# Second group norm: statistics taken per chunk inside the layer norm, application shared by two engines, loads moved

## The chip, the cores and the metric

One core of a Trainium2 chip. The metric is the device time of one execution in microseconds (us); the time given is the median of the runs shown. Engines are called as in the profile: PE (TensorE, matrix products), PEld (its weight load), DVE (VectorE), ACT (ScalarE), POOL (GpSimd), SP (SyncE, which here only issues DMAs).

## What is computed

Four layers on an image `x` of 2 x 128 x 64 x 64 in fp32. Only this part matters here: the end of layer 0 and the start of layer 1.

```python
def _gn(v, G=32, eps=1e-5):             # groups of 4 channels
    g = v.reshape(B_, G, C_ // G, H_, W_)
    m = jnp.mean(g, axis=(2, 3, 4), keepdims=True)
    s = jnp.var(g, axis=(2, 3, 4), keepdims=True)
    return ((g - m) / jnp.sqrt(s + eps)).reshape(v.shape)
...
        y = (y - mu) / jnp.sqrt(var + EPS) * ln_g + ln_b     # end of _L0_conv_ref: layer norm over channels
...
    x = x + _L0_conv_ref(_gn(x), ...)
    x = x + _L1_conv_ref(_gn(x), ...)   # starts with qkv = einsum('oc,bchw->bohw', w_qkv, x)
```

## The kernel before

Channels lie on the 128 partitions. `X` and `Y` are two tiles of 128 x 8192 that stay on the chip: two images (B = 2) of L = 4096 pixels, in chunks of CH = 512 columns, so NCH = 8 chunks to an image and 16 in all. `X` is the residual, `Y` the input or output of a stage.

The program is a row of stages. A stage is a `Block`: each engine has its own instruction list in it, engines wait for one another only through semaphores, and after the block all engines meet at a barrier that clears the semaphores (`Stage.block`, seen in the trace as waits on L68 and L70). So nothing of one stage runs beside another.

The stages that the change touches, in order:

1. The neighbourhood attention writes its output to `Y`. The last instruction is an ACT write at L502.
2. `norm_into_residual`: a block of its own, in which SP loads gain and bias (L847, L848) and waits for them; then `layer_norm_channels` with `affine`. In it, for each chunk, PE subtracts the channel mean by a product (`centre`, L746); ACT squares the result (L792) and writes it to `Y` (L793); PE sums the squares (`variance`, L754, 4 products of 128 columns). After a group of GC = 4 chunks ACT takes the root (L784) and DVE makes reciprocal rows (L805, L807, L809). PE spreads the rows over the channels (`spread`, L764), at the earliest LAG = 6 chunks behind. DVE multiplies by gain and reciprocal (L817), waits for that, and adds bias and residual into `X` (L820). DVE makes the reciprocal rows of a group only after it has scaled all chunks of the group before, since they are in this order in its list. PE's list is centre(c+2), variance(c), spread(c-6), so a spread that waits holds up the later centres. Three PSUM buffers stand behind each product.
3. `load_and_group_norm(first=False)`: DVE takes the statistics of the 16 chunks of `X` (`bn_stats`, L142), combines them per image (`bn_aggr`, L145), and forms moments; PE averages them over the group's channels (L130); ACT takes the root (L123); DVE forms the reciprocal (L159) and applies mean and reciprocal to `Y`, one instruction for each image (L162). SP and POOL have nothing to do. The branches on `first` are not taken by this call; the first group norm is inside the attention stage (L631 to L651).
4. `conv_attention`, first block (the K/V block): SP loads the weights in one queue, `wqkv` first (L887), then eight more (L895). PE waits for `wqkv`, turns it (L909), and computes keys and values for each chunk (L904, L905); behind chunk 3 it waits for the turned weights and for `beta_done`, and multiplies them (L917). `beta_done` comes from POOL, which waits until all eight other loads have landed and scales one of them (L945). ACT and DVE copy keys and values out of PSUM (L926, L938); DVE first clears the images' margins (L933, L935).
5. `conv_attention`, second block: the attention itself, from PE's L987 on.

Of the kernel before, what the change touches and what calls it, by code (L numbers as in the profile page):

```python
# [15 lines left out]
ALU = mybir.AluOpType  # L16
# [73 lines left out]
def load_and_group_norm(nc, T, first):  # L90

    X, Y = T["X"], T["Y"]
    with ExitStack() as ctx:
        sb, pb = allocator(nc, ctx, "_0" if first else "_1")
        stats = sb("gn_stats", [128, B, NCH, 6])
        mv = sb("gn_mv", [128, B, 2])
        mom = sb("gn_mom", [128, B, 2])
        grp = sb("gn_grp", [128, B, 2])
        var = sb("gn_var", [128, B])
        rstd = sb("gn_rstd", [128, B])  # L100
        ps = pb("gn_ps", [128, CH])
        S = Stage(nc, ctx, [("x_loaded", B * NCH // 2), "const_loaded", "stats_done", "aggr_done", "sq_done", "mom_done",
                            "grp_in_psum", "grp_done", "gvar_a", "gvar_b", "sd_done", "rstd_done"])
        with S.block() as block:
            @block.sync
            def _(e):
                if first:
                    for b in range(B):
                        for c in range(NCH // 2):
                            e.dma_start(X[:, b * L + c * 1024:b * L + (c + 1) * 1024],  # L110
                                        T["x"][b, :, c * 1024:(c + 1) * 1024]).then_inc(S["x_loaded"][b * NCH // 2 + c], 16)
                    for piece in S["x_loaded"]:
                        e.wait_ge(piece, 16)

            @block.scalar
            def _(e):
                if first:
                    loads = [(T["ident"], T["c_ident"]), (T["gmat"], T["c_gmat"]), (T["eps"], T["c_eps"])]
                    for dst, src in loads:
                        e.dma_start(dst[:, :], src).then_inc(S["const_loaded"], 16)  # L120
                    e.wait_ge(S["const_loaded"], 16 * len(loads))
                e.wait_ge(S["gvar_b"], 1)
                e.activation(var[:, :], var[:, :], ACT.Sqrt, bias=T["eps"][:, 0:1]).then_inc(S["sd_done"], 1)  # L123

            @block.tensor
            def _(e):
                if first:
                    e.wait_ge(S["const_loaded"], 48)
                e.wait_ge(S["mom_done"], 1)
                e.matmul(ps[:, 0:2 * B], T["gmat"][:, :], mom[:, :, :].rearrange("p b m -> p (b m)"),  # L130
                         start=True, stop=True).then_inc(S["grp_in_psum"], 1)

            @block.vector
            def _(e):
                if first:
                    e.wait_ge(S["const_loaded"], 48)
# [24 lines left out]
                for b in range(B):  # L161
                    e.tensor_scalar(Y[:, b * L:(b + 1) * L], X[:, b * L:(b + 1) * L], grp[:, b, 0:1],  # L162
                                    rstd[:, b:b + 1], ALU.subtract, ALU.mult)
# [542 lines left out]
def layer_norm_channels(nc, T, src, dst, tag, affine=None, beside=None):  # L706
# [8 lines left out]
    with ExitStack() as ctx:  # L715
# [9 lines left out]
                 "rows_high", "rows_done", "r_in_psum", "scaled", "z_done"]  # L725
# [1845 lines left out]
```

## Time and profile before

| | us |
|---|---|
| median of the runs | 3167.96 (3166.44 to 3173.08) |
| the profiled execution | 3164.15 |
| its span, first to last instruction | 3162.4 |
| attention stage, ends at | 555.1 |
| block for gain and bias | 556.2 to PE's start of the layer norm at 559.5 |
| layer norm | to 608.5 |
| group norm | 609.3 to 626.5 |
| K/V block | 627.3 to 662.7 |

Over the whole span PE is busy 91%, DVE 61%, ACT 45%, POOL 34%. Those shares are means over stages that have different limits; the touched stretch, 555 to 663, is 3.4% of the span. Times in a timeline are microseconds from the start of the span. A timeline row is: start, duration, engine, line, operation, output and inputs by their names (buffer numbers left out), count of merged instructions, and in brackets the idle time of the engine before it and what ended that.

### The profile page before, as it was taken

What the parts mean: (1) busy time and instruction counts of PE and PEld (TensorE: products, weight loads), DVE (VectorE), ACT (ScalarE), POOL (GpSimd) and SP (SyncE); (2) the same over time, 40 slices, a digit from 0 to 9 for tenths busy, and PEclk for the clock granted to TensorE, in tenths of its full rate; (3) what the DMA queues carried; (4) which work ended last, traced back from release to release, by engine and by line L of the source; (5) the groups of instructions that cost most, each with busy time, mean ns of one, the idle gap of its engine ahead of it and who ended that gap; (6) DMA issues with size and microseconds to landing.
All of it is one profiled execution on the core that took longest, in us unless ns stands there. A gap on an engine that the chain in (4) does not pass through costs nothing. (4 is left out here: it accounts for less than half of the span.)

```text
span 3162.4 us, 61588 instructions
## 1 busy us (share of the span) xinstructions
PE 2886.2 (91%) x23047; PEld 2268.1 (72%) x23047; DVE 1931.8 (61%) x3810; ACT 1436.7 (45%) x3075; POOL 1081.1 (34%) x1115
## 2 busy tenths in 40 slices
PE   5889999499976789999999999999779998999699
PEld 4667777234432559999999999899568887887455
DVE  5555567558844436666666666665457766775465
ACT  2545555221134225555555555554446675666200
POOL 3444444059914035555555555554100000000000
PEclk9999999699988799999999999999879999999699
DMA  7979784000003333444344443442200000000000
GB/s 165 176 171 181 159 182 113 6 9 1 1 3 117 127 75 80 87 84 88 80 86 88 83 89 79 87 88 54 64 7 1 1 1 1 1 1 1 8 24 30
DMA packets 419407, 213.43 MB, mean 67 GB/s; under 512 B 326260, under 2 KB 398604, under 8 KB 417324
## 3 DMA queue, kind: packets, MB, share of 16 engines
q1 hardware_dynamic: 401248, 199.32, 28.8%
q10 hardware_dynamic: 17868, 10.19, 1.7%
q8 instruction: 187, 3.06, 0.4%
q14 instruction: 104, 0.85, 0.1%
HBM read 177.82 MB, written 52.89 MB: 73 GB/s over the span
## 5 line engine op out<-in xcount | busy, mean ns | idle before, releaser
L1754 DVE TENSOR_TENSOR sl_vl_slot<-sl_psV_slot,sl_vh_slot 128x512 fp32r<-128x512 f32 x1024 | 635.7, 683 | 381.3 <-ACT sl_vh_slot L1736 379.4
L1736 ACT ACTIVATE sl_vh_slot<-sl_psV_slot 128x512 fp32r<-128x512 f32 x1024 | 529.6, 604 | 512.0 <-PE sl_psV_slot L1691 511.2
L1709 PE MATMUL sl_psY_slot<-sl_vl_slot,sp_Mh_sp 64*128 64x512 f32 x2048 | 430.8, 389 | 0.8 <-DVE sl_vl_slot L1754 0.3
L1709 PE MATMUL sl_psY_slot<-sl_vh_slot,sp_Mh_sp 64*128 64x512 f32 x2048 | 428.2, 386 | 0.0
L1709 PE MATMUL sl_psY_slot<-sl_vh_slot,sp_Ml_sp 64*128 64x512 f32 x2048 | 428.1, 386 | 0.0
L1667 POOL TENSOR_TENSOR sl_fl_slot<-sl_f_slot,sl_fh_slot 128x512 fp32r<-128x512 f32 x256 | 337.0, 1317 | 20.5
L1665 POOL CAST sl_fh_slot<-sl_f_slot 128x512 fp32r<-128x512 f32 x256 | 167.0, 652 | 450.9 <-PE sl_psV_slot L1691 449.5
L2150 DVE TENSOR_TENSOR ca_ptl_ca<-ca_psT_ca,ca_pth_ca 128x512 fp32r<-128x512 f32 (+1 forms) x272 | 183.8, 676 | 169.1 <-ACT ca_pth_ca L2087 169.1
L2087 ACT ACTIVATE ca_pth_ca<-ca_psT_ca 128x512 fp32r<-128x512 f32 (+1 forms) x272 | 159.0, 585 | 183.4 <-PE ca_psO_ca L87 180.1
L1709 PEld LDWEIGHTS sl_psY_slot<-sl_vl_slot,sp_Mh_sp 64*128 64x128 f32 x2048 | 221.0, 184 | 29.2 <-issue 12.8
L1709 PEld LDWEIGHTS sl_psY_slot<-sl_vh_slot,sp_Mh_sp 64*128 64x128 f32 x2048 | 220.9, 184 | 16.2
L1709 PEld LDWEIGHTS sl_psY_slot<-sl_vh_slot,sp_Ml_sp 64*128 64x128 f32 x2048 | 221.1, 184 | 15.5
L1691 PE MATMUL sl_psV_slot<-sl_fl_slot,sl_uh_slot 64*128 64x512 f32 x1024 | 215.1, 388 | 10.3 <-POOL sl_fl_slot L1667 10.2
L1691 PE MATMUL sl_psV_slot<-sl_fh_slot,sl_ul_slot 64*128 64x512 f32 x1024 | 214.8, 388 | 0.0
L1691 PE MATMUL sl_psV_slot<-sl_fh_slot,sl_uh_slot 64*128 64x512 f32 x1024 | 214.8, 388 | 0.0
L694 POOL TENSOR_TENSOR na_s_na<-na_s_na,na_nmax_na 128x400 f32<-128x400 f32 x128 | 109.4, 854 | 257.6 <-DVE na_nmax_na L574 239.9
L85 PE MATMUL ca_psO_ca<-ca_ptl_ca,ca_vh_ca 128*128 128x256 f32 (+1 forms) x546 | 176.9, 324 | 0.4 <-DVE ca_ptl_ca L2150 0.4
L2013 PE MATMUL ca_psT_ca<-ident,ca_s_ca 128*128 128x128 f32 x768 | 145.4, 276 | 29.8 <-DVE ca_ptl_ca L2150 14.9
L364 PE MATMUL na_psO_na<-na_v_na,na_pt_na 100*64 100x129 f32 x2048 | 141.9, 280 | 24.4 <-issue 24.4
L86 PE MATMUL ca_psO_ca<-ca_pth_ca,ca_vl_ca 128*128 128x256 f32 (+1 forms) x546 | 154.3, 283 | 0.0
L87 PE MATMUL ca_psO_ca<-ca_pth_ca,ca_vh_ca 128*128 128x256 f32 (+1 forms) x546 | 154.2, 282 | 0.0
L2078 ACT ACTIVATE ca_s_ca<-ca_s_ca,ca_nm_ca 128x512 f32<-128x512 f32 (+3 forms) x216 | 144.6, 670 | 20.3 <-DVE ca_nm_ca L2139 20.3
(396 smaller groups left out, 6142.6 us busy)
## 6 DMA issues: line engine op xcount, KB each, us to landing
sl_f_slot<-filt_hat SPq DMA_DIRECT2D x1024, 64.0 KB, 2.2
na_v_na<-na_windows SPq DMA_DIRECT2D x128, 390.0 KB
na_windows<-na_values SPq DMA_DIRECT2D x160, 113.8 KB, 7.3
na_values<-na_vo_na ACTq DMA_DIRECT2D x32, 260.0 KB, 9.0
u_hat<-fw_o_fwd SPq DMA_DIRECT2D x8, 1024.0 KB, 3.8
sl_u_slot<-u_hat SPq DMA_DIRECT2D x128, 64.0 KB, 2.2
y_hat<-sl_y_slot SPq DMA_DIRECT2D x128, 64.0 KB, 1.8
X<-in_x SPq DMA_DIRECT2D x8, 512.0 KB, 7.8
```

The lines of the kernel that those rows point to most:

```text
L85: e.matmul(out, lh, rl, start=start, stop=False)
L86: e.matmul(out, ll, rh, start=False, stop=False)
L87: return e.matmul(out, lh, rh, start=False, stop=stop)
L1665: e.tensor_copy(high, raw).then_inc(S["f_high"], 1)
L1667: e.tensor_tensor(low, raw, high, ALU.subtract).then_inc(S["f_split"], 1)
L1691: mm = e.matmul(psV[(first + par) % NPV][:, :], u_in[u % 4][pu][rows, b, :], f_in[n % NFI][pf][rows, :], start=(x == 0), stop=(x == 2))
L1709: mm = e.matmul(psY[half][:, :], left[pl][rows, :], right[pr][rows], start=kc == 0 and k == 0 and x == 0 and z == 0, stop=kc == KC - 1 and ...
L1736: e.activation(v_out(0, n, q), bank(4 * n + q), ACT.Copy).then_inc(S["v_high"], 1)
L1754: e.tensor_tensor(v_out(1, n, q), bank(m), v_out(0, n, q), ALU.subtract).then_inc(S["v_split"], 1)
L2013: tr = e.transpose(psT[g % 2][:, at:at + 128], row(P, t, (2 * m + j) * 128, 128), T["ident"][:, :])
L2087: e.activation(pt[g % 2][0][:, 0:n], psT[g % 2][:, 0:n], ACT.Copy).then_inc(S["p_high"], 1)
L2150: e.tensor_tensor(pt[g % 2][1][:, 0:n], psT[g % 2][:, 0:n], pt[g % 2][0][:, 0:n], ALU.subtract).then_inc(S["p_low"], 1)
```

## The change

- The block that loads gain and bias is dropped; the two loads are issued by SP in the layer norm's own block, and DVE waits for both at the head of its list (`gain_loaded`).
- In the layer norm with `affine`, DVE waits for its write to `X` and takes `bn_stats` of the chunk at once. The tile for the statistics is allocated outside both stages.
- `group_norm` starts with `bn_aggr`. After the reciprocal DVE forms `shift` = -mean x reciprocal, applies the norm to all of image 0 and to the second half of image 1; ACT applies it to the first half of image 1 in two pieces of 1024 columns.
- SP loads `wqkv` in the group norm's block and waits for it there; the K/V block no longer loads it or waits for it.

```diff
-def load_and_group_norm(nc, T, first):
+def group_norm(nc, T, stats, weights, weights_src):
...
             @block.sync
             def _(e):
-                if first:
...
+                e.dma_start(weights, weights_src).then_inc(S["next_loaded"], 16)
+                e.wait_ge(S["next_loaded"], 16)
...
+            @block.scalar
+            def _(e):
+                e.wait_ge(S["gvar_b"], 1)
+                e.activation(var[:, :], var[:, :], ACT.Sqrt, bias=T["eps"][:, 0:1]).then_inc(S["sd_done"], 1)
+                e.wait_ge(S["shift_done"], 1)
+                for at in (L, L + HALF // 2):
+                    e.activation(Y[:, at:at + HALF // 2], X[:, at:at + HALF // 2], ACT.Identity, bias=shift[:, 1:2], scale=rstd[:, 1:2])
+
             @block.vector
             def _(e):
-                if first:
-                    e.wait_ge(S["const_loaded"], 48)
-                for b in range(B):
-                    for c in range(NCH):
-                        if first and c % 2 == 0:
-                            e.wait_ge(S["x_loaded"][(b * NCH + c) // 2], 16)
-                        at = b * L + c * CH
-                        e.bn_stats(stats[:, b, c, :], X[:, at:at + CH]).then_inc(S["stats_done"], 1)
-                e.wait_ge(S["stats_done"], B * NCH)
                 for b in range(B):
                     e.bn_aggr(mv[:, b, :], stats[:, b, :, :].rearrange("p c s -> p (c s)")).then_inc(S["aggr_done"], 1)
...
                 e.wait_ge(S["rstd_done"], 1)
-                for b in range(B):
-                    e.tensor_scalar(Y[:, b * L:(b + 1) * L], X[:, b * L:(b + 1) * L], grp[:, b, 0:1],
-                                    rstd[:, b:b + 1], ALU.subtract, ALU.mult)
+                e.scalar_tensor_tensor(shift[:, :], grp[:, :, 0], -1.0, rstd[:, :], ALU.mult, ALU.mult).then_inc(S["shift_done"], 1)
+                e.tensor_scalar(Y[:, 0:L], X[:, 0:L], grp[:, 0, 0:1], rstd[:, 0:1], ALU.subtract, ALU.mult)
+                e.tensor_scalar(Y[:, L + HALF:2 * L], X[:, L + HALF:2 * L], grp[:, 1, 0:1], rstd[:, 1:2], ALU.subtract, ALU.mult)
...
         with S.block() as block:
+            if affine:
+                @block.sync
+                def _(e):
+                    for dst, src in zip(affine, (T["ln_g"], T["ln_b"])):
+                        e.dma_start(dst[:, :], src.unsqueeze(1)).then_inc(S["gain_loaded"], 16)
+
...
                             .then_inc(S["z_done"], 1)
+                        e.wait_ge(S["z_done"], c + 1)
+                        e.bn_stats(stats[:, c // NCH, c % NCH, :], x).then_inc(S["stats_taken"], 1)
...
+                if affine:
+                    e.wait_ge(S["gain_loaded"], 32)
...
-        S = Stage(nc, ctx, ["ln_loaded"])
-        with S.block() as block:
-            @block.sync
-            def _(e):
-                e.dma_start(gain[:, :], T["ln_g"].unsqueeze(1)).then_inc(S["ln_loaded"], 16)
-                e.dma_start(bias[:, :], T["ln_b"].unsqueeze(1)).then_inc(S["ln_loaded"], 16)
-                e.wait_ge(S["ln_loaded"], 32)
-        layer_norm_channels(nc, T, T["Y"], None, "l0", affine=(gain, bias))
+        layer_norm_channels(nc, T, T["Y"], None, "l0", affine=(gain, bias), stats=stats)
...
-                    e.dma_start(wqkv[:, :, :], T["c3_wqkv"]).then_inc(P["qkv_loaded"], 16)
...
-                    e.wait_ge(P["qkv_loaded"], 16)
```

## Rows read from the trace of the kernel before

**Rows 1.** Busy time of each engine in three stretches: layer norm, group norm, K/V block.

```profile
556.00:609.00 53.00, 36.67 (x224) 19.09 (x224) 29.40 (x44) 19.42 (x37) 0.00 (x0) 0.76 0.00 0
609.00:627.00 18.00, 0.59 (x2) 0.50 (x2) 15.98 (x27) 0.29 (x1) 0.00 (x0) 0.50 0.00 0
627.00:663.00 36.00, 30.26 (x73) 13.78 (x73) 12.75 (x33) 10.09 (x17) 4.25 (x15) 0.89 0.13 30
```

**Rows 2.** Timeline from the attention's end to the layer norm's start.

```profile
554.66 0.47 ACT L502 ACTIVATE Y<-na_psP_na,na_b_na 128x256 f32<-128x256 f32 x1 [0.79 <-PE na_psP_na L388]
...
556.20 0.38 SPq L847 DMA_DIRECT2D ln_g_l<-in_ln_g  x1
...
559.53 4.57 PE L746 MATMUL ln_psC_l<-Y,centre 128*128 128x512 f32 x6 [4.91 <-PEq L70]
```

**Rows 3.** Timeline of the group norm behind its statistics.

```profile
618.93 0.60 DVE L145 BATCH_NORM_AGGREGATE gn_mv<-gn_stats 128x2 f32<-128x48 f32 x2
...
621.60 0.17 DVE L159 RECIPROCAL gn_rstd<-gn_var 128x2 f32<-128x2 f32 x1 [0.36 <-ACT gn_var L123]
621.80 4.73 DVE L162 TENSOR_SCALAR Y<-X,gn_grp,gn_rstd 128x4096 f32<-128x4096 f32 x2
```

**Rows 4.** Timeline of the K/V block up to the product of the turned weights.

```profile
627.29 0.33 SPq L887 DMA_DIRECT2D c_wqkv_c<-in_c_wqkv  x1
...
631.52 0.90 PE L909 MATMUL c_psw_c3p<-ident,c_wqkv_c 128*128 128x128 f32 x3 [10.88 <-DMA c_wqkv_c<-in_c_wqkv]
...
637.12 1.25 POOL L945 TENSOR_SCALAR c_wker_c3p<-c_wker_c3p,c_beta_c3p 128x384 f32<-128x384 f32 x1 [93.50 <-DMA c_hspread_c3p<-in_c_hspread]
...
640.35 0.83 PE L917 MATMUL c_pseff_c3p<-c_wker_c3p,c_wturned_c3p 128*128 128x128 f32 x6
```

**Rows 5.** Timeline of the layer norm: DVE's first chunk, group changes, last chunk.

```profile
573.56 0.75 DVE L817 SCALAR_TENSOR_TENSOR ln_zg_l<-Y,ln_g_l,ln_psR_l 128x512 f32<-128x512 f32 x1 [2.20 <-PE ln_psR_l L764]
574.35 0.75 DVE L820 SCALAR_TENSOR_TENSOR X<-ln_zg_l,ln_b_l,X 128x512 f32<-128x512 f32 x1
...
575.42 0.75 DVE L817 SCALAR_TENSOR_TENSOR ln_zg_l<-Y,ln_g_l,ln_psR_l 128x512 f32<-128x512 f32 x1 [0.32 <-PE ln_psR_l L764]
...
580.59 0.95 DVE L805 RECIPROCAL ln_rstd_l<-ln_sd_l 128x128 f32<-128x128 f32 x1
...
582.24 0.66 PE L764 MATMUL ln_psR_l<-ln_rows_l,pick_row 128*128 128x128 f32 x4 [1.87 <-DVE ln_rows_l L809]
...
582.94 0.75 DVE L817 SCALAR_TENSOR_TENSOR ln_zg_l<-Y,ln_g_l,ln_psR_l 128x512 f32<-128x512 f32 x1 [0.76 <-PE ln_psR_l L764]
...
591.54 0.95 DVE L805 RECIPROCAL ln_rstd_l<-ln_sd_l 128x128 f32<-128x128 f32 x1
...
599.86 0.95 DVE L805 RECIPROCAL ln_rstd_l<-ln_sd_l 128x128 f32<-128x128 f32 x1
...
602.66 0.75 DVE L817 SCALAR_TENSOR_TENSOR ln_zg_l<-Y,ln_g_l,ln_psR_l 128x512 f32<-128x512 f32 x1 [1.21 <-PE ln_psR_l L764]
...
607.78 0.75 DVE L820 SCALAR_TENSOR_TENSOR X<-ln_zg_l,ln_b_l,X 128x512 f32<-128x512 f32 x1
```

**Rows 6.** PE's busy time and granted clock in slices of 0.5 us.

```profile
583.50:584.00 0.50, 0.50 (x5) 0.14 (x8) 0.47 (x2) 0.00 (x0) 0.00 (x0) 0.56 0.00 0
...
586.50:587.00 0.50, 0.50 (x2) 0.00 (x0) 0.50 (x1) 0.00 (x0) 0.00 (x0) 0.53 0.00 0
```

**Rows 7.** Groups by line: the statistics.

```profile
L142 DVE BATCH_NORM_STATS2 gn_stats<-X 128x6 f32<-128x512 f32 x16 | 9.6, 677 | 0.8 <-PEq L70 0.8
```

**Rows 8.** One line each: a norm applied by DVE, ACT on 1024 columns.

```profile
L651 DVE TENSOR_SCALAR Y<-X,gn_grp_na,gn_rstd_na x4: 807/808/812, 26.5 to 28.6; 128x1024 f32<-128x1024 f32 x4
...
L1353 ACT ACTIVATE sp_Mh_sp<-mx_both_sp 128x1024 fp32r<-128x1024 f32 x4 | 4.2, 1058 | 19.4 <-POOL mx_both_sp L1335 19.4
```

**Rows 9.** Sqrt's table load in the first stage, and Identity behind it.

```profile
L515 ACT ACT_TABLE_LOAD x1: 1283/1283/1283, 24.6 to 24.6; - x1
...
L452 ACT ACTIVATE na_K_na<-na_psKV_na,na_b_na x26: 687/687/690, 35.5 to 422.7; 128x512 f32<-128x512 f32 x26
```

More of the change, by code:

```diff
@@ L87, in product @@
     return e.matmul(out, lh, rh, start=False, stop=stop)
-def load_and_group_norm(nc, T, first):
+def group_norm(nc, T, stats, weights, weights_src):
     X, Y = T["X"], T["Y"]
     with ExitStack() as ctx:
[L94 to L100, printed above, removed]
+        sb, pb = allocator(nc, ctx, "_1")
+        mv, mom, grp = (sb("gn_" + n, [128, B, 2]) for n in ("mv", "mom", "grp"))
+        var, rstd, shift = (sb("gn_" + n, [128, B]) for n in ("var", "rstd", "shift"))
         ps = pb("gn_ps", [128, CH])
-        S = Stage(nc, ctx, [("x_loaded", B * NCH // 2), "const_loaded", "stats_done", "aggr_done", "sq_done", "mom_done",
-                            "grp_in_psum", "grp_done", "gvar_a", "gvar_b", "sd_done", "rstd_done"])
+        S = Stage(nc, ctx, ["next_loaded", "aggr_done", "sq_done", "mom_done", "grp_in_psum", "grp_done", "gvar_a", "gvar_b",
+                            "sd_done", "rstd_done", "shift_done"])
+        HALF = L // 2
         with S.block() as block:
@@ L106, in _ @@
             def _(e):
-                if first:
-                    for b in range(B):
[L109 to L115, printed above, removed]
-            def _(e):
-                if first:
[L118 to L123, printed above, removed]
+                e.dma_start(weights, weights_src).then_inc(S["next_loaded"], 16)
+                e.wait_ge(S["next_loaded"], 16)
             @block.tensor
             def _(e):
-                if first:
-                    e.wait_ge(S["const_loaded"], 48)
                 e.wait_ge(S["mom_done"], 1)
@@ L703, in _, with layer_norm_channels @@
                         mask_queries(g + NQ)
-def layer_norm_channels(nc, T, src, dst, tag, affine=None, beside=None):
+def layer_norm_channels(nc, T, src, dst, tag, affine=None, beside=None, stats=None):
     X = T["X"]
@@ L725, in layer_norm_channels @@
                  "rows_high", "rows_done", "r_in_psum", "scaled", "z_done"]
+        if affine:
+            names += ["gain_loaded", "stats_taken"]
         S = Stage(nc, ctx, names + beside.names if beside else names)
@@ L835, in _, with norm_into_residual @@
                     beside.low(e, 1, 1)
-def norm_into_residual(nc, T):
+def norm_into_residual(nc, T, stats):
     with ExitStack() as ctx:
@@ L842, in norm_into_residual, with conv_attention @@
         gain, bias = sb("ln_g", [128, 1]), sb("ln_b", [128, 1])
-        S = Stage(nc, ctx, ["ln_loaded"])
-        with S.block() as block:
-            @block.sync
-            def _(e):
-                e.dma_start(gain[:, :], T["ln_g"].unsqueeze(1)).then_inc(S["ln_loaded"], 16)
-                e.dma_start(bias[:, :], T["ln_b"].unsqueeze(1)).then_inc(S["ln_loaded"], 16)
-                e.wait_ge(S["ln_loaded"], 32)
-        layer_norm_channels(nc, T, T["Y"], None, "l0", affine=(gain, bias))
-def conv_attention(nc, T):
+        layer_norm_channels(nc, T, T["Y"], None, "l0", affine=(gain, bias), stats=stats)
+def conv_attention(nc, T, wqkv):
     X, Y = T["X"], T["Y"]
@@ L865, in conv_attention @@
         Kp, Vp = sb("c3_K", [128, B * PW, PW]), sb("c3_V", [128, B * PW, PW])
-        wqkv = sb("c3_wqkv", [128, 3, 128])
         wproj, effective, alpha_ident = sb("c3_wproj", [128, 128]), sb("c3_eff", [128, 128]), sb("c3_aident", [128, 128])
@@ L881, in conv_attention @@
             ps_w, ps_eff = pbi("c3_psw", [128, 3, 128]), pbi("c3_pseff", [128, 128])
-            P = Stage(nc, inner, ["c3_loaded", "qkv_loaded", "beta_done", "w_turned", "w_turned_copied", "eff_in_psum",
+            P = Stage(nc, inner, ["c3_loaded", "beta_done", "w_turned", "w_turned_copied", "eff_in_psum",
                                   "k_in_psum3", "v_in_psum3", "k_out3", "v_out3"])
@@ L2412, in build_program @@
             neighbourhood_attention(nc, T)
-            norm_into_residual(nc, T)
-            load_and_group_norm(nc, T, False)
-            conv_attention(nc, T)
+            with nc.sbuf_tensor("gn_stats_1", [128, B, NCH, 6], F32) as stats, nc.sbuf_tensor("c3_wqkv", [128, 3, 128], F32) as wqkv:
+                norm_into_residual(nc, T, stats)
+                group_norm(nc, T, stats, wqkv[:, :, :], T["c3_wqkv"])
+                conv_attention(nc, T, wqkv)
             layer_norm_channels(nc, T, X, into(Y), "la")
```

4 lines of the change are left out of this document (1 added, 3 removed).

## The prediction

> **What bounds the kernel now.** The page says that TensorE (PE) is busy 91% of the span, but the change touches some 108 us of 3162, so I read that stretch by itself: first the busy times of its three stages, then the timeline inside each, then the clock in slices of half a microsecond. PE is busy 36.7 of 53 us in the layer norm, 0.6 of 18 in the group norm and 30.3 of 36 in the first block of the convolution attention (below: the K/V block) [rows 1]. No one engine bounds all three: the layer norm alternates between PE and VectorE (DVE), the group norm is DVE alone, the K/V block is PE alone once its weights are there. Between them stand barriers at which all engines meet, so the time of each stage adds to the span and nothing overlaps across them. What is shortened in a stage is gained in full, unless that stage's next-latest wait takes it.
>
> **Part 1: the block for gain and bias goes.** ACT ends the attention stage at 554.66 + 0.47 = 555.13, SP issues the first load at 556.20, and PE starts the layer norm at 559.53 [rows 2]. Without the block PE starts one barrier after 555.13. A barrier costs 0.76 (the group norm's end at 621.80 + 4.73 = 626.53 to SP's issue at 627.29) to 1.07 (555.13 to 556.20) [rows 2, 3, 4]; I take 0.9, so PE starts at 556.0 and 3.5 us go (3.3 to 3.6). The two loads are now issued inside the layer norm, and DVE's whole program is queued behind its new wait for them. They take the 3.3 us that now lie between 556.20 and PE's start, while DVE's first row is at 573.56 - 559.53 = 14.0 us after PE's start, and the reciprocal ahead of it some 10: hidden, at no cost; without that cover it would be 3.3.
>
> **Part 2: the start's clock.** PE has been idle in both cases, about 4.9 us now and about 1.5 us then. The nearest row is an idle time of 1.87 us ahead of 582.24 [rows 5], after which the granted clock fell to 0.5 at 583.5 and came back only in the slice that begins at 586.5 [rows 6]: some 3.4 us at 1.2 GHz, worth half of that, 1.7, where PE bounds. So I take the start to be as slow as now, gain 0; if the clock holds, it is 1.7 more.
>
> **Part 3: the statistics move into the layer norm.** One bn_stats takes 0.677 by itself, but sixteen back to back take 9.62, from 609.31 to bn_aggr at 618.93, so 0.60 each [rows 3, 7]. In the layer norm a chunk costs DVE 0.79 to the dependent second operation (573.56 to 574.35) and 0.75 more, while the next chunk begins 1.86 after the first, because PE is late [rows 5]: DVE has 0.3 us free per chunk. With statistics a chunk is 0.78 + 0.78 + 0.60 = 2.16 us: the two dependent operations, each waiting for the one before it on the same engine, and the independent step to the next chunk. That is more than PE's 1.86, so DVE becomes the bound inside the groups of four chunks. Its new schedule, in the present trace's times: first chunk 573.56, four chunks of 2.16, reciprocal of the second group at 582.20 (now 580.59). From a reciprocal to the group's first chunk 2.35 passed at full clock (580.59 to 582.94) and 2.80 at half (599.86 to 602.66) [rows 5]. PE's idle time ahead of its next group grows from 1.87 to some 3.5 us, so I take 2.80 each time. The second group also waits for PE, which at half clock is slower than 2.16 a chunk: between 0 and 1.5 (one chunk at twice 1.86 less 2.16), I take 0.5. The third reciprocal: 582.20 + 2.80 + 8.64 + 0.5 = 594.1 (now 591.54); the fourth: + 11.44 = 605.6 (now 599.86); the end: + 2.80 + 8.64 + 0.08 (what bn_stats' own 0.677 exceeds its step by) = 617.1 (now 607.78 + 0.75 = 608.53). The layer norm is 8.6 longer. The group norm no longer has 9.62 of statistics: net 1.0 us gained. Of the 9.6 us moved, only about one is hidden. Bounds: a gain of 2.5 (PE never late, 2.35 in each gap) to a loss of 2 (PE at half clock over the second and third group).
>
> **Part 4: the application.** The chain from bn_aggr to the first output stays, 618.93 to 621.80, and gets one small operation more: 0.20, as from the reciprocal at 621.60 to the next start; its next operation doesn't wait for it, so this is an upper bound [rows 3]. Two images took 4.73 on DVE, 2.37 each. 128x1024 took 0.808 [rows 8], so by the line through the two a half image takes 0.808 + 1024 x (2.37 - 0.81)/3072 = 1.33, and DVE ends at 621.80 + 0.20 + 2.37 + 1.33 = 625.70, against 626.53. With up to 0.1 of the small operation hidden this is 0.8 to 1.0; I take 0.9. ACT does the other half in two pieces of 1024 columns. The nearest row is 1.06 for one of that size [rows 8], 2.1 for two: from 622.1 to 624.2, covered by DVE with 1.5 to spare; without that cover it would set the end. The added function is Identity behind Sqrt: in the first stage Sqrt's table was loaded at 24.6, and Identity ran from 35.5 with no load of its own [rows 9]; a load, if it came, is 1.28 and still inside the cover.
> The Trainium skill, "ScalarE: Activation LUTs", section What ACT_TABLE_LOAD costs, puts a switch of set at about 2.66 us with the drain. By that price and a switch, ACT would end near 626.9 instead of 624.2. The trace speaks for no switch.
>
> **Part 5: the weights.** SP now issues wqkv at 627.29, and PE's first work is at 631.52, 5.0 us after the group norm's end at 626.53 [rows 4]. The load moves into the group norm: issued at its start, the same 4.2 us to use, against a stage that is 2.87 + 3.9 = 6.8 long: hidden with over 2 us to spare, and without that cover it would cost what sticks out. PE then starts the K/V block at +0.85 instead of +5.0: 4.15 earlier. But after four chunks it waits for beta_done. PE came there 640.35 - 631.52 = 8.83 after its start [rows 4], so it will come at +9.7. POOL starts the scaling at 637.12, when the last weights have landed, +10.6 [rows 4]. Of SP's queue only the wqkv issue has gone ahead of those loads, 0.38 (its 0.33 and the step), so POOL starts at +10.2, and with 1.25 for itself beta is ready at +11.5. PE waits 1.8 us, and the step that now is at 640.35 (+13.8) comes at +11.5: the gain is 2.3, not 4.15. It is 4.15 if the loads land 1.8 earlier because wqkv is out of their way, 1.9 if nothing of the issue time is gained.
> This new idle time of 1.8 us is as long as the one of 1.87 behind which the clock fell [rows 5, 6]. The row says only that it can happen. If it does, the block, PE-bound from here, gives back 1.7. I take half of it, 0.85.
> The Trainium skill, "TensorE: Matmul & The Clock Gate", Part 1, says that the monitor runs free of the program, so that one kernel shows different numbers of cold matmuls from run to run. By it neither bound can be left out: the sum is 1.7 apart between them. No single trace can show this.
>
> **Sum.** 3.5 + 0 + 1.0 + 0.9 + 2.3 - 0.85 = 6.85 us less. On the profiled execution, 3164.15 (span 3162.4 and 1.75 around it), this gives 3157.3; the median of the runs shown is 3167.96, 3.8 above that execution, and by it the time is 3161.1. The stages behind the K/V block are unchanged and follow a barrier.
>
> **Rivals.**
> A, the clock holds at both short idle times (start of the layer norm, wait for beta): 6.85 + 1.7 + 0.85 = 9.4, so 3158.6. For it: the idle times of 1.5 and 1.8 are shorter than 1.87. Against: barely.
> B, the statistics aren't hidden at all: they are serial to DVE (9.6 instead of 8.6), and PE stays at half clock over the second group, two chunks more at 3.72 - 2.16 = 1.56. It takes 4.1 away: 2.7 gained, 3165.2. For it: longer idle times of PE between the groups. Against: after 582.24 the clock came back within 4.7 us [rows 6].
> C, the change doesn't do what it says for the weights: the wait for beta swallows the preload, as the loads behind it land as late as now or later, and the clock falls (0.85 more): 2.3 and 0.85 less, 3.7 gained, 3164.3.
> D, a switch of ACT's table at the page's price: 1.2 less, 3162.3.
> E, slower: behind the wait for beta the clock falls and stays at half. At half clock each of the twelve remaining chunks costs 1.75 more: PE's 30.26 busy in the block less the 8.83 before 640.35, over twelve, is 1.79 with the small product in it [rows 1, 4]. The gain is gone at 7.7/1.75, four to five chunks, and the kernel is slower by over 0.2% from eight on ((7.7 + 6.3)/1.75); all twelve give 3167.96 - 7.7 + 21.0 = 3181.3. Against it: in steady work the clock came back after 3.4 us [rows 6].
>
> **How the numbers follow.** Forecast 0.47, A 0.20, B 0.14, C 0.12, D 0.03, E 0.04. The measurement of this kernel can tell about 0.2%, 6.3 us, from no change, and the forecast lies just beyond that, at 0.22%. The forecast and its own scatter (the runs shown are 6.6 apart) give a little over half of their chance to faster; A nearly all, B, C and D little: 0.53 faster, 0.41 within, 0.06 slower. The range takes in A with its scatter below (3155.5) and B above (3167).
>
> **What would show each step.** Part 1: PE's first row about 0.9 after ACT's last row of the attention. Part 2: the slices of the clock there. Part 3: DVE starting chunks 2.16 apart, the layer norm 8.6 longer, idle rows of PE of 3.5 in front of each group. Part 4: ACT's two rows near 1.06 and no table load between; the norm's chain plus 3.9. Part 5: PE's first row 0.85 after the barrier, an idle row of 1.8 before the product of the turned weights released by POOL, then the clock. Wrong would be: statistics that take over 0.9 in the chain, loads that land in a different order, or a clock that falls for longer than 3.4 us.

## The result and the profile after

The changed kernel takes 3155.52 us in the median of 20 runs (3149.01 to 3162.89), the kernel before 3165.02 in 20 runs made beside them (3158.61 to 3173.08). The ratio is 0.9975, with a 95% interval of 0.9967 to 0.9983: 0.25% less, which on 3165 is 7.9 us (5.4 to 10.4). (The two medians lie 9.5 apart; the ratio, with its interval, is the better measure.) The forecast was 6.85 us less, inside that interval, and so is rival A's 9.4: the total time doesn't tell the two apart. The time given for the forecast, 3161.1, was set on the median of three runs, 3167.96, where twenty give 3165.02. So 2.9 of the 5.6 between 3161.1 and 3155.52 is the base, and 3155.52 is only just inside the range, whose lower end was 3155.5.

The profiled execution has a span of 3151.3, 11.1 less than before. Not all of that is the change. From ACT's last row of the attention to DVE's last row of the K/V block it was 107.58 (555.13 to 662.71) and is 99.61 (556.58 to 656.19): 7.97 less. The other 3.1 lie in stages that are the same in both, and in which executions differ.

Busy times by stage in the profile after (columns as in [rows 1]):

```profile
557.00:616.50 59.50, 38.03 (x224) 19.64 (x224) 39.80 (x60) 19.52 (x37) 0.00 (x0) 0.73 0.00 0
616.50:624.00 7.50, 0.59 (x2) 0.50 (x2) 5.40 (x12) 2.67 (x3) 0.00 (x0) 0.50 0.11 26
624.00:656.50 32.50, 30.61 (x73) 13.83 (x73) 12.75 (x33) 10.08 (x17) 4.23 (x15) 0.94 0.11 27
```

The group norm went from 18 us to 7.5, the layer norm got longer, with DVE's 10 us more in it, and PE's share of the K/V block rose from 84% to 94%. The granted clock at the start of the layer norm, as in [rows 6]:

```profile
562.50:563.00 0.50, 0.50 (x1) 0.00 (x0) 0.00 (x0) 0.05 (x1) 0.00 (x0) 0.50 0.00 0
563.00:563.50 0.50, 0.50 (x10) 0.24 (x9) 0.00 (x0) 0.33 (x1) 0.00 (x0) 0.81 0.00 0
```

The timeline of the layer norm, to hold against [rows 2, 5]: the start, DVE's first chunk, the first change of group, the later reciprocals and the last statistics.

```profile
556.11 0.47 ACT L481 ACTIVATE Y<-na_psP_na,na_b_na 128x256 f32<-128x256 f32 x1 [0.79 <-PE na_psP_na L367]
...
557.68 5.46 PE L733 MATMUL ln_psC_l<-Y,centre 128*128 128x512 f32 x6 [1.61 <-PEq L70]
...
572.62 0.75 DVE L804 SCALAR_TENSOR_TENSOR ln_zg_l<-Y,ln_g_l,ln_psR_l 128x512 f32<-128x512 f32 x1 [2.12 <-PE ln_psR_l L751]
...
573.41 0.75 DVE L807 SCALAR_TENSOR_TENSOR X<-ln_zg_l,ln_b_l,X 128x512 f32<-128x512 f32 x1
...
574.20 0.69 DVE L810 BATCH_NORM_STATS2 gn_stats<-X 128x6 f32<-128x512 f32 x1
...
574.80 0.73 DVE L804 SCALAR_TENSOR_TENSOR ln_zg_l<-Y,ln_g_l,ln_psR_l 128x512 f32<-128x512 f32 x1
...
581.29 0.93 DVE L792 RECIPROCAL ln_rstd_l<-ln_sd_l 128x128 f32<-128x128 f32 x1
...
582.93 0.66 PE L751 MATMUL ln_psR_l<-ln_rows_l,pick_row 128*128 128x128 f32 x4 [3.50 <-DVE ln_rows_l L796]
...
586.87 0.75 DVE L804 SCALAR_TENSOR_TENSOR ln_zg_l<-Y,ln_g_l,ln_psR_l 128x512 f32<-128x512 f32 x1 [0.97 <-PE ln_psR_l L751]
...
593.37 0.93 DVE L792 RECIPROCAL ln_rstd_l<-ln_sd_l 128x128 f32<-128x128 f32 x1
...
604.83 0.93 DVE L792 RECIPROCAL ln_rstd_l<-ln_sd_l 128x128 f32<-128x128 f32 x1
...
606.46 0.90 PE L751 MATMUL ln_psR_l<-ln_rows_l,pick_row 128*128 128x128 f32 x3 [7.00 <-DVE ln_rows_l L796]
...
615.67 0.69 DVE L810 BATCH_NORM_STATS2 gn_stats<-X 128x6 f32<-128x512 f32 x1
```

DVE's second chunk starts 2.18 after the first with no bracket behind it. Inside the groups DVE waits for PE only once more, 0.97 us at 586.87, while PE's clock is at half (583.67 to 587.08). PE waits instead: ahead of the second, third and fourth group 3.50, 3.92 and 7.00 us, where it was 1.87, 2.78 and 4.32. The group norm and the K/V block, to hold against [rows 3, 4]:

```profile
617.15 0.60 DVE L124 BATCH_NORM_AGGREGATE gn_mv<-gn_stats 128x2 f32<-128x48 f32 x2 [0.79 <-PEq L70]
...
620.10 2.41 DVE L141 TENSOR_SCALAR Y<-X,gn_grp,gn_rstd 128x4096 f32<-128x4096 f32 x1
620.22 2.37 ACT L119 ACTIVATE Y<-X,gn_shift,gn_rstd 128x1024 f32<-128x1024 f32 x2 [0.43 <-DVE gn_shift L140]
622.42 1.34 DVE L142 TENSOR_SCALAR Y<-X,gn_grp,gn_rstd 128x2048 f32<-128x2048 f32 x1
624.51 0.33 SPq L877 DMA_DIRECT2D c_wker_c3p<-in_c_wker  x1
...
624.55 0.87 PE L890 MATMUL c_psw_c3p<-ident,c_wqkv 128*128 128x128 f32 x3 [5.68 <-PEq L70]
...
632.37 1.25 POOL L926 TENSOR_SCALAR c_wker_c3p<-c_wker_c3p,c_beta_c3p 128x384 f32<-128x384 f32 x1 [87.31 <-DMA c_hspread_c3p<-in_c_hspread]
...
633.76 0.91 PE L898 MATMUL c_pseff_c3p<-c_wker_c3p,c_wturned_c3p 128*128 128x128 f32 x6
```

By the steps of the prediction, from these rows (stage end: 616.36, group norm's end: 622.42 + 1.34 = 623.76). The last column is the second pair of profiles, before_again and after_again, described below:

| step | forecast | measured in this pair of profiles | second pair |
|---|---|---|---|
| 1, PE's start behind the attention | -3.5 | 4.40 to 1.10: -3.30 | -3.30 |
| 2, PE's start to DVE's first chunk | 0 | 14.03 to 14.94: +0.91 | +0.55 |
| 3, first chunk to the end; statistics gone | +8.6 - 9.6 | 34.97 to 43.74: +8.77; -9.62 | 33.84 to 43.64: +9.80; -9.62 |
| 4, rest of the group norm | -0.9 | 8.38 to 7.40: -0.98 | -0.96 |
| 5, K/V block, from the group norm's end | -1.45 | 36.18 to 32.43: -3.75 | 36.78 to 32.38: -4.40 |
| sum | -6.85 | -7.97 | -7.93 |

The two sums agree more closely than their terms do: steps 3 and 5 differ by 1.03 and 0.65 between the pairs, in opposite directions.

### The profile page after: what moved, and what is told of

It is laid out like the page before. It is cut to its first block and busy times, and to the rows that moved or that the text cites. A ratio compares the mean times of both kernels' runs of the same rounds, so it can differ in the third digit from the quotient of the medians.

```text
span 3151.3 us, 61569 instructions
## 1 busy us (share of the span) xinstructions
PE 2887.2 (92%) x23047; PEld 2228.6 (71%) x23047; DVE 1933.9 (61%) x3811; ACT 1438.2 (46%) x3077; POOL 1080.2 (34%) x1115
## 3 DMA queue, kind: packets, MB, share of 16 engines
q10 hardware_dynamic: 17868, 10.19, 1.6%
## 5 line engine op out<-in xcount | busy, mean ns | idle before, releaser
L1690 PE MATMUL sl_psY_slot<-sl_vl_slot,sp_Mh_sp 64*128 64x512 f32 x2048 | 417.8, 389 | 0.7 <-DVE sl_vl_slot L1735 0.2
L1690 PE MATMUL sl_psY_slot<-sl_vh_slot,sp_Ml_sp 64*128 64x512 f32 x2048 | 415.1, 386 | 0.0
L1690 PE MATMUL sl_psY_slot<-sl_vh_slot,sp_Mh_sp 64*128 64x512 f32 x2048 | 415.0, 386 | 0.0
L1690 PEld LDWEIGHTS sl_psY_slot<-sl_vl_slot,sp_Mh_sp 64*128 64x128 f32 x2048 | 208.5, 184 | 37.6 <-issue 12.7
L1690 PEld LDWEIGHTS sl_psY_slot<-sl_vh_slot,sp_Mh_sp 64*128 64x128 f32 x2048 | 208.0, 184 | 24.9
L1690 PEld LDWEIGHTS sl_psY_slot<-sl_vh_slot,sp_Ml_sp 64*128 64x128 f32 x2048 | 208.2, 184 | 24.2
L1672 PE MATMUL sl_psV_slot<-sl_fl_slot,sl_uh_slot 64*128 64x512 f32 x1024 | 208.2, 389 | 10.2 <-POOL sl_fl_slot L1648 10.2
L1672 PE MATMUL sl_psV_slot<-sl_fh_slot,sl_ul_slot 64*128 64x512 f32 x1024 | 207.7, 388 | 0.0
L1672 PE MATMUL sl_psV_slot<-sl_fh_slot,sl_uh_slot 64*128 64x512 f32 x1024 | 207.5, 387 | 0.0
```

The lines of the kernel that those rows point to most:

```text
L1672: mm = e.matmul(psV[(first + par) % NPV][:, :], u_in[u % 4][pu][rows, b, :], f_in[n % NFI][pf][rows, :], start=(x == 0), stop=(x == 2))
L1690: mm = e.matmul(psY[half][:, :], left[pl][rows, :], right[pr][rows], start=kc == 0 and k == 0 and x == 0 and z == 0, stop=kc == KC - 1 and ...
```

## Experiments

These ran on two chips of the same kind. On the first (before_again, stats_back, wqkv_back, rows_ahead) the kernel before takes 3135.31 us in 17 runs, on the second (all others) 3133.65 in one run and 3137.64 in nine. The difference to 3165 lies ahead of the layer norm (the attention ends between 526 and 532 instead of at 555), so I compare lengths of stages, and total times only with the kernel before beside them. Block_back, dve_apply, small_first and rows_ahead_stats_back were executed once each, with times of 3129.70, 3132.38, 3126.74 and 3124.04. Runs of one kernel lie up to 10.5 us apart, so from these four only stages are read. "The stretch" is attention's end to K/V block's end.

**The two kernels again.**

> The kernel before, once more, for a second profile. If the delay of the weights in the K/V block belongs to the program (theory: an instruction transfer that falls among these loads), alpha's issue again takes near 1.9 us, wqkv lands after about 4.2 us and the K/V block takes 36.2 us. If it was a chance event of one execution, alpha is issued in 0.4 us, wqkv lands after some 2.5 us and the block takes about 34.5 us.

> The changed kernel once more, on the same chip as the versions above and in as many rounds. Theory: a gain of 8 to 9 us over the kernel before (0.25 to 0.29%), of which the stretch from the attention's end to the K/V block's end shows all; in the profile that stretch is again 98.5 to 100 us, no issue of SP in the K/V block takes over 0.45 us, and PE waits less than 0.3 us for POOL's scaled weights. Rival: a good part of the gain lies outside this stretch, or comes and goes with the clock, so that the stretch's length is off by over 1.5 us.

The kernel before: stretch 107.60, against 107.58. The layer norm from first chunk to end took 33.84 instead of 34.97: behind PE's idle time of 1.87 us the clock stayed full this time. The K/V block took 36.78. The long issue is there again, but at the load ahead of alpha (1.82 us for bker, then 0.43 for alpha), and wqkv landed after 3.7. The changed kernel: stretch 99.67, against 99.61, no long issue, K/V block 32.38. Its time was 3124.98, a ratio of 0.9962 (0.9948 to 0.9975) to 3137.64. The gain in the stretch is 7.9 both times. On 3137.64 the interval of the ratio is 7.8 to 16.3 us, so a gain of 7.9 is just compatible with the total; whether anything beyond the stretch was gained isn't shown.

**Statistics back in the group norm.**

```diff
-                        e.wait_ge(S["z_done"], c + 1)
-                        e.bn_stats(stats[:, c // NCH, c % NCH, :], x).then_inc(S["stats_taken"], 1)
...
+                for c in range(B * NCH):
+                    e.bn_stats(stats[:, c // NCH, c % NCH, :], X[:, c * CH:(c + 1) * CH]).then_inc(S["stats_done"], 1)
+                e.wait_ge(S["stats_done"], B * NCH)
```

> The changed kernel with the statistics put back into the group norm, all else as changed. Theory (hardly anything is hidden): the layer norm from DVE's first chunk to its end goes back from 43.7 to about 35.0 us, the group norm grows by 9.6, so the two stages together are 0.9 us longer, and the total is +0.9, not to be told from the changed kernel. Rival (the statistics are mostly hidden and the gain of the change is theirs): the two stages together are 5 us longer or more, and most of the gain over the kernel before is gone.

First chunk to the layer norm's end 35.18, group norm 17.01: 52.19 together, against 43.74 + 7.40 = 51.14. By this pair, moving the statistics is worth 1.05 us, of 9.6 us moved. The ratio to the kernel before, 0.9963 (0.9948 to 0.9978), can't be told from the changed kernel's 0.9962 on the other chip, and the stretch is 99.53, against 99.61 and 99.67. The theory (hardly anything is hidden) holds; its size depends on the clock. Six profiles have this layer norm with the statistics in it: 43.64, 43.74, 43.93 and 43.94 us, and 45.00 and 45.18 where PE was at half clock for 6.8 us around the second group instead of for 3.4. Three have it without: 34.97 and 35.18 with 3.4 us of half clock there, and 33.84 with none. Where the clock was at half for 3.4 us the difference of the means is 8.7, so 0.9 is hidden; over all nine it is 9.6, so nothing is. In its timeline the statistics are again one block of 9.6:

```profile
577.45 9.59 DVE L124 BATCH_NORM_STATS2 gn_stats<-X 128x6 f32<-128x512 f32 x16 [0.77 <-PEq L70]
```

**The block for gain and bias back.**

```diff
...
+        S = Stage(nc, ctx, ["ln_loaded"])
+        with S.block() as block:
+            @block.sync
+            def _(e):
+                e.dma_start(gain[:, :], T["ln_g"].unsqueeze(1)).then_inc(S["ln_loaded"], 16)
+                e.dma_start(bias[:, :], T["ln_b"].unsqueeze(1)).then_inc(S["ln_loaded"], 16)
+                e.wait_ge(S["ln_loaded"], 32)
```

> The changed kernel with gain and bias loaded in a block of their own again. Theory: PE starts the layer norm 4.4 us behind the attention's last ACT row instead of 1.1, and from there to DVE's first chunk it takes about 14 us either way (the clock is at half at the start in both cases), so the stretch from the attention's end to the K/V block's end is 3.3 us longer. Rival: behind the short gap the start is slower, because the clock stays at half for longer (14.9 against 14.0 us to DVE's first chunk in the two profiles at hand); then the block costs only 2.4 net.

PE starts 4.40 behind the attention, 3.30 later than without it. From there to the first chunk it takes 14.25. With the short gap that distance has two values in ten profiles: 13.68 to 13.97 in seven, 14.94 to 15.20 in three, on average 14.24; with the long gap it is 14.03, 14.60 and 14.25 in three. So the start is cold in both cases and costs the same on average. The stretch is 103.89, 4.3 more than in the changed kernel's first profile: 3.3 is the block, and 1.4 is the second group of the layer norm, where PE stayed at half clock for longer (13.5 us from reciprocal to reciprocal, against 12.1); the start was 0.7 shorter. The slice in which the clock came back in that group, 6.8 us after it had fallen:

```profile
562.50:563.00 0.50, 0.50 (x9) 0.16 (x9) 0.43 (x1) 0.50 (x2) 0.00 (x0) 0.69 0.00 0
```

**Application by DVE alone.**

```diff
-                e.wait_ge(S["shift_done"], 1)
-                for at in (L, L + HALF // 2):
-                    e.activation(Y[:, at:at + HALF // 2], X[:, at:at + HALF // 2], ACT.Identity, bias=shift[:, 1:2], scale=rstd[:, 1:2])
...
-                e.tensor_scalar(Y[:, L + HALF:2 * L], X[:, L + HALF:2 * L], grp[:, 1, 0:1], rstd[:, 1:2], ALU.subtract, ALU.mult)
+                e.tensor_scalar(Y[:, L:2 * L], X[:, L:2 * L], grp[:, 1, 0:1], rstd[:, 1:2], ALU.subtract, ALU.mult)
```

> The changed kernel with the norm applied by DVE alone, as before. Theory: from the first output row to the group norm's end 4.73 us instead of 3.66, and the chain ahead of it 2.87 instead of 2.95: the group norm is 1.0 longer, all else the same. Rival: ACT beside DVE slows DVE down, so that without ACT less than 1.0 is lost; then a half image of 2048 columns cost DVE more than the 1.33 worked out from the rows.

```profile
590.78 0.60 DVE L120 BATCH_NORM_AGGREGATE gn_mv<-gn_stats 128x2 f32<-128x48 f32 x2 [0.79 <-PEq L70]
...
593.66 2.41 DVE L136 TENSOR_SCALAR Y<-X,gn_grp,gn_rstd 128x4096 f32<-128x4096 f32 x1
595.98 2.41 DVE L137 TENSOR_SCALAR Y<-X,gn_grp,gn_rstd 128x4096 f32<-128x4096 f32 x1
```

The group norm is 8.40 long instead of 7.40, as the theory had it. A whole image takes 2.41 with or without ACT beside it, so ACT doesn't slow DVE. "All else the same" missed: the layer norm took 45.00, one of the two cases of long half clock above.

**wqkv back at the head of the K/V block's queue**, with PE's wait; and **a load of 0.5 KB in its place**.

```diff
...
+                    e.dma_start(wqkv[:, :, :], T["c3_wqkv"]).then_inc(P["qkv_loaded"], 16)
                     loads = [(wker[:, :, :], T["c3_wker"]),
...
+                    e.wait_ge(P["qkv_loaded"], 16)
```

```diff
+                    e.dma_start(probe[:, :], T["c_eps"]).then_inc(P["probe_loaded"], 16)
                     loads = [(wker[:, :, :], T["c3_wker"]),
...
+                    e.wait_ge(P["probe_loaded"], 16)
```

> The changed kernel with the load of wqkv put back at the head of the K/V block's queue, with PE's wait for it. The K/V block took 36.2 us before and 32.4 after (from the group norm's end to its last DVE row). Theory 1, the queue: wqkv ahead of the other loads delays them, so the issue of alpha is held up (1.9 us instead of 0.4) and wqkv lands after 4.2 instead of 2.3: the block is 36.2 again, +3.8. Theory 2, an instruction fetch: in the kernel before one transfer of instructions fell among these loads and held one DMA engine for about 1.7 us; here it falls outside them, as in the changed kernel, so wqkv lands after some 2.5 us, alpha is issued in 0.4, and the block is only some 34 us: +1.5 to +2.

> The changed kernel (wqkv stays in the group norm); in the K/V block a load of 0.5 KB into a tile of its own is put at the head of SP's queue, where wqkv stood. In each profile with wqkv there, the third or fourth issue took 1.6 to 1.9 us instead of 0.43, and one transfer of instructions fell among the loads; in none without it. Theory 1, the bytes: 192 KB ahead of the others do it, so with 0.5 KB no issue takes over 0.45 us, and POOL starts 9.1 us behind the group norm's end (8.6 and one issue of 0.43). Theory 2, the place in the program: one more instruction in SP's list brings the transfer of instructions, and the long issue with it, back among the loads, so an issue takes over 1.5 us and POOL starts at 10.2 or later.

With wqkv back the K/V block took 35.26, between the two theories. Its timeline:

```profile
598.33 0.33 SPq L865 DMA_DIRECT2D c_wqkv<-in_c_wqkv  x1
...
599.19 1.56 SPq L873 DMA_DIRECT2D c_bker_c<-in_c_bker  x1
...
600.79 0.43 SPq L873 DMA_DIRECT2D c_alpha_c3p<-in_alpha  x1
...
601.76 0.90 PE L887 MATMUL c_psw_c3p<-ident,c_wqkv 128*128 128x128 f32 x3 [9.04 <-DMA c_wqkv<-in_c_wqkv]
...
607.81 1.25 POOL L923 TENSOR_SCALAR c_wker_c3p<-c_wker_c3p,c_beta_c3p 128x384 f32<-128x384 f32 x1 [88.10 <-DMA c_hspread_c3p<-in_c_hspread]
```

The group norm ends at 597.62 here, so POOL starts at +10.19, against +8.61 in the changed kernel: 0.38 is wqkv's own issue, 1.13 the long issue of bker. The total time's ratio is 0.9987 (0.9978 to 0.9996): half of the gain is gone by the 0.9975 of the first comparison, two thirds by 0.9962. The K/V block grew by 2.83 (35.26 - 32.43); the stretch grew by only 2.05, since the start of its layer norm was 0.97 shorter. With 0.5 KB at the head no issue took over 0.44 and POOL started at +9.10, as the bytes theory had it. But the version with rows ahead and the statistics back (rows_ahead_stats_back, below) has no wqkv in this queue and has the long issue all the same, with a K/V block of 33.67 where the nine profiles without a long issue have 32.37 to 32.92:

```profile
587.28 0.33 SPq L881 DMA_DIRECT2D c_wker_c3p<-in_c_wker  x1
587.66 0.42 SPq L881 DMA_DIRECT2D c_bker_c<-in_c_bker  x1
588.14 1.69 SPq L881 DMA_DIRECT2D c_alpha_c3p<-in_alpha  x1
...
596.42 1.25 POOL L930 TENSOR_SCALAR c_wker_c3p<-c_wker_c3p,c_beta_c3p 128x384 f32<-128x384 f32 x1 [81.58 <-DMA c_hspread_c3p<-in_c_hspread]
```

So bytes ahead are not needed for it. What goes with it is in the view of the DMA queues: the queue that carries instructions (q8) had one transfer among these loads in each of the four profiles with a long issue (the kernel before twice, wqkv back, and this one), and none in the nine without. The first line is from the kernel before, 627 to 631; the second from the changed kernel, 624 to 632, which has no line for q8:

```profile
q8 instruction: 1, 0.02, 2.7%
```

```profile
q1 hardware_dynamic: 1024, 0.86, 44.1%
```

2.7% of 16 engines over 4 us is 1.7 us of one DMA engine. In the other three profiles the same working gives 1.3, 1.0 and 1.2 us, and in all four the view lists the transfer within 0.4 us of the start of the long issue. So the two go together; which holds up which isn't shown: SP could as well be waiting for the instructions themselves. What decides where that transfer falls was not found: the 0.5 KB load, which has the same count of issues as wqkv back, didn't bring it.

**Reciprocal rows made one chunk into the group before**, with the statistics in the layer norm and without.

```diff
                 for q in range(NG):
-                    deviation_rows(q)
+                    if q == 0 or not affine:
+                        deviation_rows(q)
                     for c in range(q * GC, (q + 1) * GC):
                         scale(c)
+                        if affine and c % GC == 0 and q + 1 < NG:
+                            deviation_rows(q + 1)
```

> The changed kernel; in the layer norm with gain and statistics, DVE makes the reciprocal rows of the next group behind the first chunk of a group instead of behind the last. Theory (DVE is the bound inside the groups, and PE is held only by the order of DVE's list): DVE never waits for PE at a change of group, so from its first chunk to the end it takes 16 x 2.16 + 3 x 1.64 = 39.5 us instead of 43.7: 4.2 us less. PE's idle times of 3.5 to 7 us are gone and its clock stays full. Rival (PE sets the pace, or the clock): PE's work at a change of group is only moved, and the stage stays within 1 us of 43.7.

> The changed kernel with the statistics back in the group norm, and the reciprocal rows of the next group made behind the first chunk of a group. Theory (in the layer norm PE needs 1.86 us a chunk while it centres and sums, 1.45 at DVE's pace behind that; DVE needs 1.54 without and 2.16 with statistics): DVE's first chunk to the end takes 28 to 31 us, the group norm 17.0, together 45 to 48, against the 46.6 of the kernel with rows ahead and statistics in the layer norm (39.2 + 7.4). So the statistics are hidden for 1 us or less here too. Rival: with PE running ahead, DVE's waits for PE stay at 5 us or more without statistics, so that both together take 49 or more and the statistics are hidden for 2.5 or more.

With statistics: first chunk to the end 39.22 instead of 43.74, 0.3 less than the theory's 39.5, and behind the first chunk no DVE row of a chunk has a bracket. One part of the theory missed: PE's clock didn't stay full. It fell at 560.4, behind the first wait of PE for DVE to empty a buffer (1.40 us at 558.60), and was at half for the rest of the layer norm, where PE waits 1.07 to 2.59 us at a time. DVE, which bounds the stage, wasn't held up by it. The stretch is 93.79, the ratio to the kernel before 0.9949 (0.9936 to 0.9963). Of the 5.8 us by which the stretch is shorter, 4.5 are this reordering and 1.2 a shorter start (13.70 instead of 14.94). Without statistics: 28.14, inside the 28 to 31 given, and with a group norm of 17.01 it makes 45.15, just inside the 45 to 48, and less than 39.22 + 7.40 = 46.62. So once PE is out of the way, the statistics cost 11.1 us in the layer norm (39.22 - 28.14) and 9.6 in the group norm: in these two profiles moving them is a loss of 1.5, where I expected a gain of up to 1. A chunk takes 1.44 without and 2.16 with them, a difference of 0.72, not 0.60. Timeline of the version with statistics:

```profile
547.55 0.74 DVE L804 SCALAR_TENSOR_TENSOR ln_zg_l<-Y,ln_g_l,ln_psR_l 128x512 f32<-128x512 f32 x1
548.33 0.75 DVE L807 SCALAR_TENSOR_TENSOR X<-ln_zg_l,ln_b_l,X 128x512 f32<-128x512 f32 x1
549.11 0.69 DVE L810 BATCH_NORM_STATS2 gn_stats<-X 128x6 f32<-128x512 f32 x1
549.72 0.73 DVE L804 SCALAR_TENSOR_TENSOR ln_zg_l<-Y,ln_g_l,ln_psR_l 128x512 f32<-128x512 f32 x1
```

The steps are 0.78, 0.78 and 0.61. Without statistics the bias operation is followed by one that doesn't need it, 0.67 later; here its successor waits for it.

**Statistics of a chunk between the two operations of the next.**

```diff
...
                         e.scalar_tensor_tensor(zg[c % 2][:, :], centred(c), affine[0][:, 0:1], psR[c % 3][:, :],
                                                ALU.mult, ALU.mult).then_inc(S["scaled"], 1)
+                        if c >= 1:
+                            statistics(c - 1)
                         e.wait_ge(S["scaled"], c + 1)
...
-                        e.wait_ge(S["z_done"], c + 1)
-                        e.bn_stats(stats[:, c // NCH, c % NCH, :], x).then_inc(S["stats_taken"], 1)
...
+                if affine:
+                    statistics(NC2 - 1)
```

> The kernel with rows ahead; in addition the statistics of a chunk are taken between the two operations of the next chunk, so that the two waits of an operation for the one just before it on DVE are gone. Theory (a chunk with statistics costs 2.16 because 0.78 + 0.78 are steps to a dependent operation, not because bn_stats takes more than its 0.60): a chunk costs 0.67 + 0.60 + 0.67 = 1.94, so from DVE's first chunk to the end it takes 16 x 1.94 + 3 x 1.64 + 0.7 = 36.7 us, 2.5 less than the 39.2 with rows ahead alone, and the stretch from the attention's end to the K/V block's end is 91.3 (99.6 in the changed kernel, 107.6 before). Rival: bn_stats takes longer beside these operations than back to back, and the stage stays within 1 us of 39.2.

```profile
550.66 0.74 DVE L808 SCALAR_TENSOR_TENSOR ln_zg_l<-Y,ln_g_l,ln_psR_l 128x512 f32<-128x512 f32 x1
551.32 0.69 DVE L801 BATCH_NORM_STATS2 gn_stats<-X 128x6 f32<-128x512 f32 x1
551.93 0.73 DVE L813 SCALAR_TENSOR_TENSOR X<-ln_zg_l,ln_b_l,X 128x512 f32<-128x512 f32 x1
552.58 0.74 DVE L808 SCALAR_TENSOR_TENSOR ln_zg_l<-Y,ln_g_l,ln_psR_l 128x512 f32<-128x512 f32 x1
```

A chunk takes 1.92 for 1.94, first chunk to the end 35.74 for 36.7, and with the group norm 43.14: 2.0 less than with the statistics in a block of their own. The stretch is 90.78 for 91.3, 8.9 less than the 99.67 of the changed kernel beside it. The total doesn't show that much: 3121.97 is 3.0 less than the changed kernel's 3124.98, and the ratio of 0.9952 (0.9938 to 0.9965) can't be told from 0.9962, nor from that with rows ahead alone. In the profiles the attention, the same in both, ended 5.1 us later here (532.38 and 527.29); whether that belongs to the program or to the one execution isn't shown.

**The same, with rows ahead in the other three grouped layer norms too** (the condition `affine` becomes `NG > 1`).

> The interleaved kernel with the reciprocal rows made one chunk into the group before in the other three grouped layer norms too. Theory: there DVE has one operation a chunk and waits for PE, which itself waits for the rows only while DVE finishes a group, so each of the three gets 2 to 4 us shorter, 6 to 12 in all, 0.2 to 0.4% below the interleaved kernel. Rival: PE sets the pace there (1.86 a chunk) and the rows come in time already, so that nothing changes beyond what the clock does by chance.

3102.10, a ratio of 0.9889 (0.9874 to 0.9904): the best version, 1.1% below the kernel before and clear of the changed kernel. In the last layer norm DVE's first to last chunk took 26.3 us (2889.5 to 2915.8) in the changed kernel and 20.8 here (2874.2 to 2895.0); in the other two 26.1 and 26.2 became 20.5 and 20.6. That is 16.7 us, of the 19.9 between the medians of this and the interleaved kernel, and more than the 6 to 12 expected: each of the three got 5.5 to 5.6 shorter, not 2 to 4. In the last one DVE's waits for PE fell from 13.6 us to 6.3, and the waits of PE's weight loads for the rows from 6.0 to 1.4. So the theory's direction held, and its price for the wait was too small.

## Why the prediction came out as it did

The total came out near the forecast, and in part by luck: step 5 gave 2.3 us more than forecast, step 2 took 0.9 us that the forecast didn't have, and step 3 held to 0.15 us in one pair of profiles and missed by 1.2 in the other.

**Step 1** held: 3.30 for 3.5. A barrier behind the attention took 1.10 instead of 0.9.

**Step 2** held on average over thirteen profiles (14.24 with the short gap, 14.29 with the long one), and missed in both pairs: I bounded it between 0 and 1.7 of gain and had no loss. In the profile after, the clock was at half from 556.4 and rose only at 563.2, 5.5 us behind PE's start, where it had been 3.5 before. "Some 3.4 us" at half clock was one case, not the case: over all profiles the clock rose 2.9 to 6.1 us behind PE's start. A clock that falls for longer than 3.4 us was one of the signs of being wrong that I had listed, and it came.

**Step 3** held nearly row by row in this pair. On the time scale of the old trace (0.94 added) the reciprocals came at 582.2, 594.3 and 605.8, and the end at 617.3, for 582.2, 594.1, 605.6 and 617.1. About one of 9.6 us is hidden where the clock behaves alike in both kernels (8.7 us longer, 0.9 hidden), and none over all the profiles (9.6 longer); in the second pair the step is a loss of 0.2. So the account of who waits for whom held, and the 1.0 rests on the clock. I had taken 3.5 us of idle time for PE in front of each group; it was 3.5, 3.9 and 7.0. What I didn't see is that the change itself made a chunk's two operations slower, by 0.1 (the bias operation's step is 0.67 without bn_stats behind it, and 0.78 with it), and that what held the stage was the place of the reciprocal rows in DVE's list. [rows 5] show it: PE's bracket of 1.87 names DVE's rows.

**Step 4** held: 0.98 for 0.9, and 1.34 for the half image of 1.33. ACT's pieces took 1.23 each, not 1.06: my row was of a plain cast. The Trainium skill, "ScalarE: Activation LUTs", section What ACT_TABLE_LOAD costs, gives 186 ns and 0.833 a column with immediates, and some 93 more for each pointer operand. With two of them that is an estimate of 1.225 us for 1024 columns; the profile has 1.225 to 1.240. No table load came between, so rival D falls.

**Step 5** is the one that missed: 3.75 for 1.45. Two terms of the sum were wrong. The wait for beta was taken as 1.8 us, from loads that would land 0.38 earlier; they landed 1.98 earlier (POOL at +8.61 instead of +10.59), so PE, which arrived at +9.9, waited 0.1. And with no idle time the clock didn't fall, so the 0.85 wasn't due. The sign of the error was open to me: the issue of alpha took 1.87 in the old trace where its neighbours took 0.43, and I carried those 1.4 us over as if they belonged to the loads. They went with a transfer of instructions that fell among them. I had named 4.15 as the upper bound, if the loads land 1.8 earlier, but gave it no weight. The reason named there, wqkv out of the way, was only part of it: the long issue can come without wqkv, and was worth about 1.2 us in POOL's start. That it is absent behind the change is a gain that the change didn't plan, and nothing shows what brought it.

Of rival B (the statistics not hidden, and half clock over the second group) the time didn't come, but both of its causes did, in part: nothing is hidden on average, and in two of the six profiles with this layer norm the clock was at half for 6.8 us in the second group, which cost some 1.3 us, not 3.1. Nor did the clock come back each time: after the fall at 593.9 it was at half until 628.0, 3.5 us into PE's work in the K/V block; in the kernel before it was so from 593.8. Rival C falls, since the loads landed earlier. E falls too: in none of the profiles did the clock fall in the K/V block behind the wait, not even with 0.97 us of idle time in the version with 0.5 KB at the head. The wait of 1.8 us that A, C and E were about never came, so none of them was put to the test at that length. Rival A got its second half, for another reason than a clock that holds through a wait.

## What to carry to other kernels

Work moved beside other work is hidden only up to the slack of the engine that gets it, per chunk: some 0.3 us of slack in the first two of four groups, and none in the rest, hid at most 1 us of 9.6 here. Before filling an engine's idle time, look at who it waits for and why; here PE waited for rows that DVE could have made three chunks earlier. That reordering, free of any added work, took 4.5 us out of this layer norm, and 16.7 out of the other three, where the whole change took 7.9 out of its stretch. And where a loop has two dependent operations on one engine, independent work goes between them, not behind them.

## What was not expected of the hardware

A step from one operation of 128x512 to the next on DVE is 0.66 to 0.67 where the next is independent and 0.78 where it waits for the one before. One transfer of instructions of 1.0 to 1.7 us among a queue's loads went with one issue of 1.56 to 1.87 us instead of 0.43, and with a last landing 1.2 to 1.6 us later (POOL's start, less the 0.38 of wqkv's issue where it was in the queue). Behind a gap of PE of 1.6 us, as behind one of 4.9, the granted clock went to half in all thirteen profiles, in four of them only 0.1 to 0.9 us after PE had started again, and it was back at full 2.9 to 6.1 us behind PE's start. Behind the gap of 1.87 us in the layer norm of the kernel before it fell in one execution and stayed full in another.
